# Row preparations spread differently over the chunks, and the tail's loads released in two parts

### What is the reference?

```python
# x: (2, 512, 256)
q, k, v = silu(dwconv(x @ Wq.T)), silu(dwconv(x @ Wk.T)), silu(dwconv(x @ Wv.T))   # causal, 4 taps
k = k * 128 ** -0.5
a, beta = sigmoid(x @ Wa.T + ba), sigmoid(x @ Wb.T + bb)
def step(St, inp):                     # for each token, 16 heads
    kt, qt, vt, at, bt = inp
    Sk = einsum('bhij,bhj->bhi', St, kt)
    err = Sk - vt
    Sn = at[..., None] * St - (bt[..., None] * err)[..., None] * kt[:, :, None, :]
    return Sn, einsum('bhij,bhj->bhi', Sn, qt)
o = (out - mu) * rsqrt(var + 1e-05) * ln_g + ln_b       # per head
x = layernorm(x + (o * sigmoid(x @ Wg.T)) @ Wo.T)
z = x @ ternary(W_syn).T + b_syn                        # 1024 wide
hidden = where(z >= the 102nd largest of its row, relu(z), 0)
x = layernorm(layernorm_affine(x + hidden @ ternary(W_out).T + b_out))
```

### What was edited?

The second preparations move from leaf 5 of chunks 5 to 9 to leaf 3 of chunk 0, so that from chunk 0's leaf 4 on leaf m issues the preparation of leaf m + 3. In chunk 15 that leaves five preparations (leaves 0 to 4) where there was one (leaf 0). The wait of the first centring matmul for the last preparation's eviction is dropped; the later ones keep it. The tail's loads are issued in two parts. The first (norm constants, `bsyn`, `pick`, gate, output weights) waits for what it waited for before, but for 120 instead of 128 sets of columns. The second (`fold`, `xo`, feed-forward weights and the rest) waits for all 128 sets and their transposes. `fold` changes from the first group, which the centring waits for, to the group of the gate and output weights.

```diff
-    TWO_AT = (0,) + tuple(LEAVES * c + 5 for c in range(5, 10))
+    TWO_AT = (0, 3)
...
             if last and 3 <= l < 2 + OUT_CHUNKS:
                 pe.wait_ge(sig["scaled_far"], c)
-                pe.wait_ge(sig["ct_ev"], STEPS)
+                if l > 3:
+                    pe.wait_ge(sig["ct_ev"], STEPS)
...
     def prepared(eng):
         eng.wait_ge(sig["ci"], STEPS)
+        eng.wait_ge(sig["ct_mm"], STEPS)
+
+    def decays_free(eng):
+        eng.wait_ge(sig["ci"], STEPS - LEAVES)
         eng.wait_ge(sig["kk"], CHUNKS - 1)
         eng.wait_ge(sig["gb_mm"], STEPS)
...
-    wo, xo, gam = sb("wo", [P, H, HID]), sb("xo", [P, HID]), sb("gam", [P, HID])
-    pick, fold = sb("pick", [P, BLOCKS, P]), sb("fold", [P, CHUNK])
+    wo, pick = sb("wo", [P, H, HID]), sb("pick", [P, BLOCKS, P])
+    xo, gam, fold = sb("xo", [P, HID]), sb("gam", [P, HID]), sb("fold", [P, CHUNK])
...
-    first = [(norm[:, :], din["norm"]), (lngb[:, :], din["lngb"]), (bsyn[:, :], din["bsyn"]), (pick[:, :, :], din["pick"]), (fold[:, :], din["fold"])]
+    first = [(norm[:, :], din["norm"]), (lngb[:, :], din["lngb"]), (bsyn[:, :], din["bsyn"]), (pick[:, :, :], din["pick"])]
...
-    mixed = [(gate[:, :, :], scratch["gate"]), (wo[:, :, :], din["woT"]), (xo[:, :], din["xo"])]
+    mixed = [(gate[:, :, :], scratch["gate"]), (wo[:, :, :], din["woT"]), (fold[:, :], din["fold"]), (xo[:, :], din["xo"])]
...
     def sync(sp):
-        tiles_free(sp)
+        decays_free(sp)
         for dst, src in first:
             sp.dma_start(dst, src).then_inc(sig["norm_in"], 16)
-        for dst, src in mixed:
+        for dst, src in mixed[:2]:
+            sp.dma_start(dst, src).then_inc(sig["mixed_in"], 16)
+        tiles_free(sp)
+        for dst, src in mixed[2:]:
             sp.dma_start(dst, src).then_inc(sig["mixed_in"], 16)
         for dst, src in loads:
             sp.dma_start(dst, src).then_inc(sig["loaded"], 16)
```

More of the change, by code:

```diff
@@ L1725, in values_free, with finish @@
         eng.wait_ge(sig["ct_ev"], STEPS)
-    return finished, prepared, values_free, last_read
-def finish(nc, ctx, sem, parts, ps, din, scratch, out, keep, norms, tiles_free, values_free, last_read, start):
+    return finished, decays_free, prepared, values_free, last_read
+def finish(nc, ctx, sem, parts, ps, din, scratch, out, keep, norms, decays_free, tiles_free, values_free, last_read, start):
     used = 0
@@ L2083, in build @@
             norms = {}
-            recurred, prepared, values_free, last_read = recur(nc, mem, sem, parts, ps, din, scratch, keep, norms, hooks, projected, first_stored, store_rest, stored)
+            recurred, decays_free, prepared, values_free, last_read = recur(nc, mem, sem, parts, ps, din, scratch, keep, norms, hooks, projected, first_stored, store_rest, stored)
         with ExitStack() as mem:
-            finish(nc, mem, sem, parts, ps, din, scratch, out, keep, norms, prepared, values_free, last_read, recurred)
+            finish(nc, mem, sem, parts, ps, din, scratch, out, keep, norms, decays_free, prepared, values_free, last_read, recurred)
         block = ctx.enter_context(nc.Block())
```

### Where does the old version spend its time?

How to read it: one execution, slowest core, us unless ns; L and a number is a source line. 1 busy time by engine, 2 the same in 40 slices (tenths; PEclk the granted TensorE clock), 3 DMA queues, 4 the chain that set the end, 5 groups by cost and what they waited for, 6 DMA issues and landing times.

```text
span 639.3 us, 23661 instructions; the slowest of 8 cores (634.3 to 639.3 us)
## 1 busy us (share of the span) xinstructions
PE 587.6 (92%) x9611; PEld 396.0 (62%) x9611; DVE 430.4 (67%) x1145; ACT 294.9 (46%) x925; POOL 391.8 (61%) x485
## 2 busy tenths in 40 slices
PE   9979898897899999899999999999899999899885
PEld 6444444665677676676767767667676776565453
DVE  2698999963446567466564765766667676736696
ACT  3876876854556444435444444444434343231200
POOL 8183848574456587767778778787475959550000
PEclk9999999999799999999999999999999999999999
DMA  7349796987254743646435443353222320380000
GB/s 225 136 127 296 215 291 202 253 258 215 85 149 142 243 135 100 187 129 219 135 117 164 149 140 101 106 195 103 86 102 85 103 85 19 106 310 2 0 1 9
DMA packets 52286, 91.51 MB, mean 143 GB/s; under 512 B 4161, under 2 KB 33858, under 8 KB 49874
## 3 DMA queue, kind: packets, MB, share of 16 engines
q1 hardware_dynamic: 52178, 89.99, 44.8%
HBM read 64.81 MB, written 24.84 MB: 140 GB/s over the span
## 4 chain that ended last, share of the span: by engine, by line
PE 72%; DVE 12%; issue 5%; POOL 5%; ACT 4%; DMA 1%; SPq 0%; POOLq 0%; DVEq 0%
PE ps L952 24%; PE ps L236 8%; PE ps L1005 5%; PE ps L926 5%; PE ps L1205 4%; PE ps L947 4%; DVE p_y L323 4%; PE ps L965 3%; PE ps L986 2%; DVE p_zw L2028 2%; DVE p_top L2022 2%; PE ps L1041 2%; POOL p_state L1591 2%; PE ps L970 2%; PE ps L217 1%
## 5 line engine op out<-in xcount | busy, mean ns | idle before, releaser
L1591 POOL TENSOR_TENSOR p_wd<-p_wd,p_rows 128x128 f32<-128x128 f32 (+2 forms) x95 | 107.1, 1128 | 64.0 <-DVE p_wd L1390 63.7
L952 PE MATMUL ps<-p_wd,p_gp 32*32 32x128 f32 x2688 | 108.9, 271 | 0.9 <-issue 0.9
L1244 ACT ACTIVATE p_rows<-ps 128x128 f32<-128x128 f32 (+1 forms) x128 | 37.8, 295 | 151.7 <-PE ps L926 151.4
L236 PE MATMUL ps<-p_xT,p_w 128*128 128x512 f32 (+1 forms) x256 | 94.2, 522 | 2.5 <-DVE p_y L323 2.5
L323 DVE SCALAR_TENSOR_TENSOR p_y<-ps,p_cw,p_y 128x511 f32<-128x511 f32 (+2 forms) x144 | 79.7, 607 | 21.2 <-ACT p_y L266 20.8
L1394 DVE SCALAR_TENSOR_TENSOR p_first<-ps,keep_sc,p_rows 128x128 f32<-128x128 f32 x128 | 44.5, 347 | 66.8 <-PE ps L952 56.0
L952 PEld LDWEIGHTS ps<-p_wd,p_gp 32*32 32x32 f32 x2688 | 70.2, 104 | 15.7 <-issue 12.9
L236 PEld LDWEIGHTS ps<-p_xT,p_w 128*128 128x128 f32 x256 | 45.9, 192 | 51.8 <-issue 45.2
L1394 DVE SCALAR_TENSOR_TENSOR p_u<-ps,keep_sc,p_ru 128x128 f32<-128x128 f32 x128 | 44.8, 350 | 47.5 <-PE ps L952 46.2
L1591 POOL TENSOR_TENSOR p_state<-p_state,p_decay 128x512 f32<-128x512 f32 x56 | 70.9, 1276 | 0.0
L1591 POOL TENSOR_TENSOR p_ru<-p_rows 128x128 f32<-128x128 f32 x127 | 62.6, 495 | 6.7 <-ACT p_kt L1244 5.7
(11 more groups left out here) (209 smaller groups left out, 1169.3 us busy)
## 6 DMA issues: line engine op xcount, KB each, us to landing
p_decay<-scratch_ac SPq DMA_DIRECT2D x14, 1024.0 KB, 5.7
p_ia<-scratch_ia SPq DMA_DIRECT2D x14, 512.0 KB, 4.4
p_ke<-scratch_ke SPq DMA_DIRECT2D x14, 512.0 KB, 5.3
p_w<-wpack SPq DMA_DIRECT2D x13, 512.0 KB, 11.6
p_rows<-scratch_al SPq DMA_DIRECT2D x104, 64.0 KB
scratch_ia<-p_ia SPq DMA_DIRECT2D x2, 2048.0 KB, 10.4
scratch_ke<-p_ke SPq DMA_DIRECT2D x2, 2048.0 KB, 12.1
scratch_ia<-p_ia SPq DMA_DIRECT2D x2, 1792.0 KB, 8.5
```

Source lines behind the costliest of these rows:

```text
L236: mm = nc.tensor.matmul(ps[:, BANK[u], 0:n], w[hg % 2][:, what, k, hh, :], xT[:, k, lo:S], start=(k == 0), stop=(k == KT - 1))
L952: return nc.tensor.matmul(out, lhsT, rhs, start=False, stop=True, skip_group_check=True)
L1244: copy = lambda o, i: nc.scalar.activation(o, i, ACT.Copy)
L1591: mul = lambda o, a, b: nc.gpsimd.tensor_tensor(o, a, b, ALU.mult)
```

### What were the times without the change?

| what | value |
|---|---|
| time, median of 2 runs | 644.09 us (642.81 to 645.37) |
| the profiled execution, its own time | 641.11 us |
| its span, slowest core (range of the cores) | 639.3 us (634.3 to 639.3) |
| busy PE / PEld / DVE / ACT / POOL | 92% / 62% / 67% / 46% / 61% |
| chain that ended last, by engine | PE 72%, DVE 12%, issue 5%, POOL 5%, ACT 4%, DMA 1% |
| chunk 6 (295 to 322 us): PE busy, clock granted | 25.80 of 27.00 us, 1.00 |
| chunk 15 (546.7 to 575 us): PE busy, DMA rate | 25.35 of 28.30 us, 234 GB/s |
| 575 to 600 us: PE busy, DMA rate | 23.12 of 25.00 us, 2 GB/s |

### What happened to the run time?

Faster: a run takes 0.78% less time than it did.

The changed kernel takes 638.59 us (median of 11 runs, 636.32 to 641.26), the kernel before 643.06 us in 10 runs beside it. The ratio of the means is 0.9922, with a 95% interval of 0.9900 to 0.9944: 5.0 us less, between 3.6 and 6.4 (the medians differ by 4.5 us). Executions in which the cores of one die ran at a clearly lower clock than the others are left out of every ratio, and of the last two experiments, where some cores ran at a granted clock near 0.95, only the stalls and the undisturbed chunks are read, not the times.

The account below looks back on a forecast made before the run. TensorE was taken to set the pace mid-kernel. The terms -2.7 (doubled leaves), +0.5 (chunk 0), +0.3 and -0.4 (chunk 15) gave -2.3 us, from 644.1 to 641.8 us, range 638.8 to 644.6.

Parts of the forecast that it names:

- The doubled leaves of chunks 5 to 9: Leaf 5 of chunks 5 to 9: removing the second preparation saves 0.31 to 0.65 us each, likeliest 2.7 us in all.
- 0.31 us of displaced work: Chunks 5 to 9, TensorE: one row preparation, two transposes, displaces the next matmul by 0.31 us.
- 0.34 us of waiting for ScalarE's columns: Chunks 5 to 9: after the doubled leaf, the following preparation waits 0.34 us for ScalarE's columns.
- nothing was forecast for chunks 1 to 4: Chunks 1 to 4: the forecast sum has no term for them.
- a loss of 0.5 us for the extra preparation: Leaf 3 of chunk 0: one preparation moved there costs about 0.5 us.
- the first term: Chunk 15: the preparation in leaf 4 finds no idle gap and costs about 0.3 us.
- The preparations of leaves 1 to 3: Chunk 15: these preparations fit in TensorE's idle gaps of 0.31, 0.38 and 1.19 us.
- The won part: Chunk 15, first centring: without the fold matrix ahead of it, the wait for constants shrinks by 0.4 us.
- The split loads cost nothing: Tail: feed-forward weights, released near 560 us, are read some 10 us after the output weights' 583 us; no cost.

Follow-up runs that it names:

- the last two experiments: Changed kernel with chunk 0's extra preparation in leaf 6, not 3: chunk 0 33.6 us; kernel before with 1.1 MB loads issued at chunk 0's end: late stalls 1.0 +- 0.4 us.

### Why was the prediction wrong?

**The main cause of the outcome.** 5.0 us were gained. The chunks' durations on eight cores divide it up: 3.2 us from five second preparations that are no longer there, 1.8 us from a wait of GpSimd in chunks 1 to 4 that is gone, 0.9 +- 0.35 us in chunk 0, where stalls of an unknown cause got shorter, less 0.24 us in chunk 15 and the tail. (Chunks 10 to 14 take 0.16 us longer; the sum, 5.5 us gained, lies within the interval of 3.6 to 6.4 us.)

**The forecast as a whole** was 2.3 us less, 641.8 us, with 638.8 as the lower bound; the measured time is 638.59 us. The direction was right and the size less than half of what was measured. About 1 us of the distance in absolute time is the reference: the two runs of before that the forecast started from had a median of 644.09 us, ten have 643.06 us.

**The doubled leaves of chunks 5 to 9: right in mechanism, a little low in size.** Forecast were 0.31 us of displaced work and 0.34 us of waiting for ScalarE's columns, together 1.6 to 3.2 us, likeliest 2.7. Measured: 0.62 to 0.66 us in each chunk, 3.2 us. Both parts go in every chunk, also in 8 and 9, which have no gate matmuls. With the distance of three leaves reached only in chunk 5, chunks 6 to 9 kept their 2.6 us, and with the second preparations of 6 to 9 kept, they lost them.

**The step that failed: nothing was forecast for chunks 1 to 4.** The change was read as one that removes and adds preparations, and the only prices were TensorE's. But it also moves each preparation from leaf 4 of chunk 0 to leaf 5 of chunk 5 one leaf further ahead. GpSimd had waited at leaf 7 for rows prepared only two leaves ahead before it decayed the second half of the state, and TensorE waited for that half: 0.93 us at the end of chunk 4, where a table load of 1.28 us and a sigmoid of 0.60 us hold ScalarE up. It is worth 0.95 us in chunk 4 and 0.85 us in chunks 1 to 3. With nothing changed but GpSimd's order in leaf 7 of those chunks (state before rows), chunk 4 fell from 27.44 to 26.45 us and chunks 1 to 3 by 1.0 us. This shows the cause in chunk 4; in chunks 1 to 3 the sums agree, but not each chunk, and at the end of chunk 2 TensorE showed no wait for the state to begin with. The page of before had the sign: GpSimd sat idle for 5.7 us before `ru`, its product of rows and decays, waiting for ScalarE's `kt`; after the change it was 0.8 us.

```profile
L1591 POOL TENSOR_TENSOR p_ru<-p_rows 128x128 f32<-128x128 f32 x127 | 62.6, 495 | 6.7 <-ACT p_kt L1244 5.7
```

I had looked only at how full TensorE was in chunk 6, where the distance is larger already.

The Trainium skill, "ScalarE: Activation LUTs", section "What ACT_TABLE_LOAD costs", gives 1283 ns for the load and about 1380 ns more for a drain. The load agrees with the 1.28 us here; the sigmoid starts 1.29 us after the load does (262.03 to 263.32), so the row shows no drain behind it.

**Chunk 0: the wrong sign.** Forecast was a loss of 0.5 us for the extra preparation. The preparation costs 0.9 us of work and waits there, by the difference of the rest of the chunk, but the stalls in which TensorE waits for nothing that the profile shows fall from 4.1 us to 2.3 us, for a gain of 0.9 us. They stand at four fixed places of TensorE's stream. At the third they came to 0.61 us in the mean without an extra preparation, 1.04 us with it in leaf 6, behind this place, and nothing with it in leaf 3, ahead of it; at the fourth to 0.95, 0.23 and 0.16 us. So extra work ahead of a place goes with a shorter stall there; whether it is the work or the distance of three leaves that begins with it, no run separates. What stretches the stalls was tried by moving 1.1 MB of loads out of the middle of chunk 0: 1.0 +- 0.4 us of late stalls were left, against 1.57 +- 0.20 us, and the cause stays open.

**Chunk 15: small, and the wrong sign.** Forecast were 0.3 us lost in leaf 4, and 0.4 us won because the centring waits for fewer constants; measured 0.24 us lost, nearly the 0.3 us of the first term. The preparations of leaves 1 to 3 did go largely into idle time, as forecast: the 0.31 us before leaf 1's product are gone, and 0.17 of 0.38 us are left before leaf 3's. The won part didn't come: the wait of 1.19 us for the constants stood on one core of eight only, the one that the page shows; after the change three cores wait, for 0.16 to 1.09 us, and with the loads changed alone the tail kept its 90.6 us.

**The split loads cost nothing, as forecast.** The second part is released by leaf 4's preparation at 557.25 us, the output products start 25.7 us after it, and in the stretch from 572 to 597 us only 1 GB/s is still moved. With the loads changed alone, chunk 15 and the tail took 90.59 us, against 90.61 us before.

### What carries over to other kernels?

When work is prepared ahead by one engine for others, ask of each reader how near to its need the preparation comes, also of an engine that is 61% busy: in its fixed order, a short wait for something not urgent can delay something urgent behind it. If only that order is wrong, try changing the order of two instructions: here it gave in chunks 1 to 4 what the greater distance gave, though the time of the whole kernel did not show it (ratio 0.9983, 0.9943 to 1.0022). Read the prices from several chunks and several cores; here one core's DMA wait and one chunk's timeline stood for eight and sixteen.

### What did the runs show of the hardware that was not expected?

TensorE's stalls without a releaser in chunk 0 are evenly spaced in its stream of instructions. On core 7 before, the windows between three of them (busy time and count of PE, PEld, DVE, ACT and POOL, then the granted clock, the DMA engines' busy share and GB/s):

```profile
140.51:147.52 7.01, 4.71 (x127) 3.46 (x126) 2.67 (x6) 1.54 (x6) 3.38 (x8) 1.00 0.88 274
147.52:155.42 7.90, 5.40 (x127) 4.04 (x127) 2.35 (x7) 2.71 (x11) 5.33 (x8) 1.00 0.65 190
```

253 and 254 matmuls and weight loads lie between them, and each stall in chunk 0 is 0.2 to 3.8 us long, over all cores and kernels. The Trainium skill, "Runtime: NRT & Kernel Launch", section "Instruction fetch mechanics", says that an engine's instructions come in blocks of 256 over a DMA queue of its own, and that the cost of a boundary is mostly hidden. The spacing agrees with this case; the cost doesn't, if these are such boundaries, at 4.1 us a core in chunk 0 of the kernels without the extra preparation. That the fetch makes the stalls is not shown, only that their places fit. In chunk 11, at the same instruction in every kernel, such a stall came on three of eight cores of the kernel before (0.3 to 0.9 us), but on all eight with the second preparations of chunks 6 to 9 kept (0.5 to 1.5 us) and on seven with GpSimd's order changed (0.3 to 1.7 us), far from either edit. What sets its length stays open.
